# A front in pieces of one token tile, stack transfers issued by two engines, and row maxima placed by small matmuls

## The edit

The first half's front works per token tile: x comes in three transfers (tile 0, tile 1, half 1), the third behind the weights of q and k, and normalisation, transposes and the first half's projection follow these pieces. `mid` goes from ScalarE to VectorE. Slots 3 and 5 of half 0 are issued by ScalarE between its other steps. Each transfer still moves a whole slot. The maxima of tile 0 reach the stack by 16 small matmuls that write partitions 96 to 98 of a bank, and four copies by ScalarE; tile 1's go in two turns instead of one. v's bias is added when the transposed attention is copied out, in place of a product with the projection's weights. VectorE fills half of the rows of ones. The steps of all engines are put in a new order.

```diff
 PE_STEPS = """
-    warm0.0-9 hT0 warm1.0-2 qk0.0-3 hT1 qk1.0 v0 qk1.1-3 v1 bv0 max0.0-3 max1.0-2 turn0.0 max1.3-7 max2.0
-    exp0.0-1 max2.1-2 turn1.0 exp0.2 max2.3 pv0.0 max2.4 exp0.3 max2.5 pv0.1 max2.6 pv0.2 max2.7 pv0.3 max2.8
...
+    warm0.0-9 hT0 warm1.0-2 hT1 qk0.0 qk0.2 qk0.1 qk0.3-4 qk0.6 qk0.5 qk0.7 hT2 qk1.0 qk1.2 qk1.1 v0 qk1.3 v1
+    max0.0-1 max1.0-3 row0.0 max0.2-3 row0.1 max1.4 exp0.0 max1.5 exp0.1 max1.6 row0.2 max1.7 max2.0 turn1.0
+    row0.3 pv0.0 max2.1 exp0.2 max2.2 pv0.1 max2.3 exp0.3 max2.4 pv0.2 max2.5 exp1.0 max2.6 turn1.1 pv0.3 max2.7
...
 ACT_STEPS = """
-    hT0 hi0.0-1 mid0.0 hi0.2 mid0.1 hi0.3 hT1 mid0.2-3 v0 hi1.0-2 mid1.0-1 hi1.3 mid1.2 v1 mid1.3 turn0.0
...
+    hT0 hT1 hi0.0 hi0.2 hi0.1 hi0.3 hT2 hi1.0 stack0.3 hi1.2 hi1.1 stack0.5 v0 hi1.3 v1 row0.0-1 exp0.0-1 row0.2
...
 DVE_STEPS = """
-    lnh0 h0 lnh1 h1 rest0.0-3 rest1.0-2 v0 rest1.3 bv0 max0.0-3 max1.0-7 max2.0-5 rmu0 max2.6-9 norm0.0
...
+    lnh0 lnh1 h0 h1 lnh2 rest0.0 h2 rest0.2 rest0.1 mid0.0 mid0.2 rest0.3 mid0.1 mid0.3 rest1.0 rest1.2 rest1.1
+    v0 mid1.0 rest1.3 mid1.2 mid1.1 rmu0 mid1.3 max0.0-1 max1.0-3 max0.2-3 max1.4-7 max2.0-9 norm0.0 max2.10-14
...
 SP_STEPS = """
-    stack0.0-1 stack0.3-4 stack0.2 stack0.5 stack1.0-1 stack1.3-4 stack1.2 stack1.5 rows0.0 rows1.0 rows2.0-1
-    wmix0 rows3.0-3 store0.0 store1.0 store2.0 store3.0-1"""
+    stack0.0-1 stack0.4 stack0.2 stack1.0-1 stack1.3-4 stack1.2 stack1.5 rows1.0-1 rows2.0-1 wmix0 rows3.0-3
+    store0.0 store1.0 store2.0 store3.0-1"""
...
+    FRONT = [(0, 1), (1, 2), (2, 4)]
...
-    TURNS = [1, 1, 2, 4]
+    TURNS = [2, 2, 2, 4]
+    ROWED = (0,)
...
+            load_x(0)
+            load_x(1)
             sp.dma_start(wqk_sb[:], w_qk).then_inc(wqk_loaded, 16)
             sp.dma_start(columns_sb[:], columns).then_inc(columns_loaded, 16)
+            load_x(2)
...
-                        mm = pe.matmul(qk_bank[c][:, 0:HS], wqk_sb[:, i, tile(c)], hT[:, i, half(t)],
-                                       start=(i == 0), stop=(i == NF - 1))
+                        pe.wait_ge(hT_ready, piece + 1 + (i if t else 0))
+                        mm = pe.matmul(qk_bank[col][:, (first - t * TPH) * P:(end - t * TPH) * P], wqk_sb[:, i, tile(col)],
+                                       hT[:, i, first * P:end * P], start=(i == 0), stop=(i == NF - 1))
...
-                if step == "bv":
...
+                if step == "row":
...
+                    for e in range(GH):
+                        mm = pe.matmul(row_bank[n % 2][KROWS:MROWS, tile(e)], parts_of_head(t, c * GH + e), ident_b[:],
+                                       start=True, stop=True)
+                    mm.then_inc(row_ps, 1)
...
+                if step == "stack":
+                    stack_slot(act, t, c)
+
+                if step == "row":
+                    n, i, first = row_groups.index((t, c)), c * GH // HPF, c * GH % HPF
+                    act.wait_ge(row_ps, on_pe["row", t, c])
+                    act.activation(stack[KROWS:MROWS, t // TPH, first:first + GH, 0, i, tile(t % TPH)],
+                                   row_bank[n % 2][KROWS:MROWS, :].rearrange("p (h q) -> p h q", h=GH), ACT.Copy).then_inc(row_in, 1)
...
-                    act.activation(attnT[:, t].rearrange("p i q -> p (i q)")[:, features(t, c)],
-                                   attnT_bank(t, c)[:, features(t, c)], ACT.Copy).then_inc(attnT_ready, 1)
+                    for i in feature_range(t, c):
+                        last = act.activation(attnT[:, t, i], attnT_bank(t, c)[:, tile(i)], ACT.Identity,
+                                              bias=bv_columns[:, i:i + 1])
+                    last.then_inc(attnT_ready, 1)
...
+                if step == "mid":
+
+                    dve.wait_ge(rest_ready, on_dve["rest", t, c])
+                    dve.tensor_copy(parts[:, t, c // NF * PARTS + 1, c % NF], rests[:, t, c]).then_inc(mid_ready, 1)
```

More of the change, by code:

```diff
@@ new lines @@
+    row0.3 pv0.0 max2.1 exp0.2 max2.2 pv0.1 max2.3 exp0.3 max2.4 pv0.2 max2.5 exp1.0 max2.6 turn1.1 pv0.3 max2.7
+    exp1.1 max2.8 exp1.2 max2.9 heads0.0 max2.10 exp1.3 max2.11 pv1.0 turn2.0 exp1.4 max2.12 exp1.5 max2.13
+    attnT0.0 max2.14 exp1.6 max2.15 exp1.7 max3.0 proj0.0 max3.1 exp2.0-1 max3.2 turn2.1 pv1.1-3 max3.3 exp2.2-3
+    max3.4 heads1.0 exp2.4 max3.5 exp2.5 max3.6 exp2.6 yT0.0 max3.7 exp2.7 max3.8 exp2.8 pv2.0 turn3.0 max3.9
+    exp2.9-10 max3.10 pv2.1 turn3.1 exp2.11 max3.11-12 k0.0 exp3.0 max3.13 exp3.1 max3.14 turn3.2 exp3.2 max3.15
@@ new lines @@
+    exp3.3 pv2.2-3 turn3.3 exp3.4-5 r0.0 heads2.0 exp3.6-7 w0.0 attnT2.0 attnT1.0 exp3.8-9 pv3.0 exp3.10 proj1.0
+    exp3.11-12 proj2.0 exp3.13-14 pv3.1 yT1.0 exp3.15 pv3.2-3 heads3.0 yT2.0 heads3.1 k1.0 attnT3.0-1 proj3.0-1
+    r1.0 k2.0 w1.0 yT3.0-1 r2.0 w2.0 k3.0-3 r3.0-1 w3.0-3"""
+ACT_STEPS = """
+    hT0 hT1 hi0.0 hi0.2 hi0.1 hi0.3 hT2 hi1.0 stack0.3 hi1.2 hi1.1 stack0.5 v0 hi1.3 v1 row0.0-1 exp0.0-1 row0.2
+    turn1.0 row0.3 exp0.2-3 exp1.0 turn1.1 heads0.0 exp1.1-3 turn2.0 exp1.4-5 attnT0.0 exp1.6-7 exp2.0 turn2.1
+    exp2.1 heads1.0 exp2.2-8 yT0 turn3.0 exp2.9-10 turn3.1 exp2.11 exp3.0-1 turn3.2 relu0.0 exp3.2-3 sq0
+    heads2.0 turn3.3 exp3.4-6 r0 exp3.7 attnT1.0 exp3.8-10 attnT2.0 exp3.11-14 yT1 exp3.15 heads3.0-1 yT2
+    attnT3.0-1 relu1.0 sq1 r1 relu2.0 col3 sq2 am3.0-3 r2 relu3.0-1 r3"""
@@ L98, in block_program @@
     NQK = 2 * NF
+    FRONT = [(0, 1), (1, 2), (2, 4)]
+    HT_READS = [1, 2, 2 + NF]
     MAX_HEADS = [S // ((t + 1) * P) for t in range(NT)]
@@ L114, in block_program @@
     on_pe, on_act, on_dve, on_pool = (counted(order) for order in (pe_steps, act_steps, dve_steps, pool_steps))
-    maxima = [(t, c) for t in range(NT) for c in range(MAX_CHUNKS[t])]
-    exps = [(t, c) for t in range(NT) for c in range(EXP_CHUNKS[t])]
-    turns = [(t, r) for t in range(NT) for r in range(TURNS[t])]
+    maxima = [(t, c) for step, t, c in pe_steps if step == "max"]
+    exps = [(t, c) for step, t, c in pe_steps if step == "exp"]
+    turns = [(t, r) for t in range(NT) for r in range(TURNS[t]) if t not in ROWED]
+    row_groups = [(t, g) for t in ROWED for g in range(NG)]
     with ExitStack() as ctx:
@@ L201, in block_program @@
             [pv_bank, turn_bank], [exp_bank[0], exp_bank[1]], pv_bank, [turn_bank, exp_bank[0]])
-        x_loaded = [sem(f"x_loaded{f}") for f in range(HALVES)]
+        x_loaded = [sem(f"x_loaded{n}") for n in range(len(FRONT))]
         wqk_loaded, wv_loaded, wproj_loaded, wmix_loaded = (
@@ L301, in group_parts, with parts_of_head @@
             return max_parts[:, t, r * PARTS * heads:(r + 1) * PARTS * heads]
+        def parts_of_head(t, h):
+            r = h * TURNS[t] // H
+            i = h // HPF - feature_tiles(t, r)[0]
+            by_part = group_parts(t, r).rearrange("p (i s h) -> p i s h", i=len(feature_tiles(t, r)), s=PARTS)
+            return by_part[:, i, :, h % by_part.shape[3]]
         def reads_of(t):
@@ L315, in rows_of, with part_ready, stack_slot @@
             return slice(HD * PAIRED + c - PAIRED, KROWS, len(SLOTS) - PAIRED)
[L317 to L325, removed]
+        def part_ready(queue, f, side, part, i):
+            c = side * NF + i
+            if part == 0:
+                queue.wait_ge(hi_ready, on_act["hi", f, c])
+            elif part == 1:
+                queue.wait_ge(mid_ready, on_dve["mid", f, c])
+            else:
+                queue.wait_ge(low_ready, on_pool["low", f, c])
+        def stack_slot(queue, f, slot):
+            of_queries, of_keys = SLOTS[slot]
+            for i in range(NF):
+                part_ready(queue, f, 0, of_queries, i)
+                part_ready(queue, f, 1, of_keys, i)
+            both = parts[:, f, of_queries:PARTS + of_keys + 1:PARTS + of_keys - of_queries]
+            queue.dma_start(stack[rows_of(slot), f], both).then_inc(stack_loaded[f], 16)
         def difference(engine, t):
@@ L340, in _, with load_x @@
         def _(sp):
-            sp.dma_start(x_sb[:, 0:TPH], x[half(0)].rearrange("(n p) d -> p n d", p=P)).then_inc(x_loaded[0], 16)
-            sp.dma_start(x_sb[:, TPH:NT], x[half(1)].rearrange("(n p) d -> p n d", p=P)).then_inc(x_loaded[1], 16)
+            def load_x(n):
+                first, end = FRONT[n]
+                sp.dma_start(x_sb[:, first:end], x[first * P:end * P].rearrange("(n p) d -> p n d", p=P)).then_inc(x_loaded[n], 16)
+            load_x(0)
+            load_x(1)
             sp.dma_start(wqk_sb[:], w_qk).then_inc(wqk_loaded, 16)
             sp.dma_start(columns_sb[:], columns).then_inc(columns_loaded, 16)
+            load_x(2)
             sp.dma_start(wproj_sb[:], w_proj).then_inc(wproj_loaded, 16)
@@ L353, in _ @@
                 if step == "stack":
[L355 to L359, removed]
+                    stack_slot(sp, t, c)
                 if step == "rows":
@@ L387, in _ @@
                 if step == "hT":
+                    first, end = FRONT[t]
                     pe.wait_ge(h_ready, on_dve["h", t, 0])
```

(77 more changed lines are left out.)

56 lines of the change are left out of this document (22 added, 34 removed).

## The computation

```python
x = x + attention(layernorm(x))       # 16 heads of 16, causal, softmax; heads 0 to 2 weigh a region of the keys by 1.6
x = x + channel_mix(layernorm(x))

def attention(h):
    q, k, v = split(h @ W_qkv + b_qkv)
    p = softmax(causal(q @ k.T / sqrt(16)))
    p[0:3] = renormalised(p[0:3] * region)
    return concat_heads(p @ v) @ W_proj + b_proj

def channel_mix(y):
    y_prev = y shifted by one token
    r = sigmoid((mu_r * y + (1 - mu_r) * y_prev) @ W_r)
    k = (mu_k * y + (1 - mu_k) * y_prev) @ W_k
    return r * (square(relu(k)) @ W_v)
```

## Where the time went without the edit

| what | value |
|---|---|
| time, median of 3 runs | 87.12 us (84.66 to 87.16) |
| time of the profiled execution | 84.37 us |
| its span, slowest core | 82.6 us (cores 80.7 to 82.6) |
| TensorE matmul busy | 73.6 us, 89% |
| VectorE busy | 53.5 us, 65% |
| ScalarE busy | 46.7 us, 57% |
| GpSimd busy | 32.5 us, 39% |
| chain that ended last | PE 67%, DVE 12%, POOL 7%, DMA 4%, issue 4%, ACT 3% |

### Its profile

The page is one execution under the profiler, slowest core; times in us unless marked ns, Lnnn a source line. Parts: engine busy times, 40 slices in busy tenths (PEclk is TensorE's granted clock), DMA queues, the critical chain, the costliest instruction groups (busy, mean ns, idle before and its releaser), DMA issues.

```text
span 82.6 us, 2172 instructions; the slowest of 8 cores (80.7 to 82.6 us)
## 1 busy us (share of the span) xinstructions
PE 73.6 (89%) x802; PEld 58.5 (71%) x802; DVE 53.5 (65%) x163; ACT 46.7 (57%) x104; POOL 32.5 (39%) x89
## 2 busy tenths in 40 slices
PE   1995998899987878999999997999999999899950
PEld 1994986888864535577878765858888797796940
DVE  0058325108399998999999997666073667965860
ACT  6981239458500106558965964589779863636410
POOL 5851306602633607735783486153330562020000
PEclk9999999999999999999999999999999999999999
DMA  0957400399657920000000460000001000000112
GB/s 10 269 129 256 156 6 0 72 243 303 196 137 197 326 66 0 5 5 8 3 4 11 98 283 9 0 1 1 0 9 63 0 0 8 0 4 0 63 63 64
DMA packets 5368, 6.35 MB, mean 77 GB/s; under 512 B 750, under 2 KB 4590, under 8 KB 5358
## 3 DMA queue, kind: packets, MB, share of 16 engines
q1 hardware_dynamic: 5358, 6.22, 26.8%
HBM read 2.50 MB, written 0.52 MB: 37 GB/s over the span
## 4 chain that ended last, share of the span: by engine, by line
PE 67%; DVE 12%; POOL 7%; DMA 4%; issue 4%; ACT 3%; POOLq 0%
PE pv_bank L505 10%; PE exp_bank L484 9%; DVE neg_max L759 8%; PE max_bank L447 5%; DMA x_sb<-x 4%; PE exp_bank L418 4%; PE turn_bank L379 3%; PE front_bank L406 3%; PE front_bank L539 2%; PE pv_bank L406 2%; PE back_bank L582 2%; PE front_bank L597 2%; PE turn_bank L406 2%; PE back_bank L406 2%; PE max_bank L451 2%
## 5 line engine op out<-in xcount | busy, mean ns | idle before, releaser
L644 ACT ACTIVATE probs<-exp_bank 128x512 f32<-128x512 f32 x40 | 22.2, 596 | 9.0 <-PE exp_bank L484 8.8
L769 DVE CUSTOM_DVE_ANT_0 masked_scores<-max_bank,causal 128x384 bf16<-128x384 f32 (+1 forms) x32 | 19.0, 621 | 2.9 <-PE max_bank L447 2.2
L447 PE MATMUL max_bank<-stack 96*128 96x256 bf16 (+1 forms) x48 | 14.2, 312 | 1.4 <-DVE neg_max L759 1.2
L484 PE MATMUL exp_bank<-stack 99*128 99x128 bf16 x160 | 14.4, 219 | 0.0
L918 POOL TENSOR_SCALAR_AFFINE_SELECT probs<-probs 128x512 f32<-128x512 f32 (+2 forms) x17 | 10.4, 618 | 8.1 <-ACT probs L644 8.0
L484 PEld LDWEIGHTS exp_bank<-stack 99*128 99x128 bf16 x160 | 10.7, 97 | 2.9 <-issue 0.4
L505 PE MATMUL pv_bank<-probs,values 128*32 128x128 f32 x288 | 10.9, 277 | 0.5 <-POOL probs L918 0.4
L505 PEld LDWEIGHTS pv_bank<-probs,values 128*32 128x32 f32 x288 | 7.1, 109 | 2.6 <-POOL probs L918 1.1
L887 POOL TENSOR_TENSOR parts<-rests,parts 128x256 bf16<-128x256 f32 x8 | 5.3, 672 | 9.1 <-ACT parts L633 9.1
L837 POOL TENSOR_TENSOR rstd<-veps,minus_half 128x1 f32<-128x1 f32 (+1 forms) x6 | 3.7, 609 | 11.9 <-DVE veps L712 11.9
L447 PEld LDWEIGHTS max_bank<-stack 96*128 96x128 bf16 x48 | 4.7, 97 | 5.1 <-DVE neg_max L759 2.2
(11 more groups left out here) (151 smaller groups left out, 138.0 us busy)
## 6 DMA issues: line engine op xcount, KB each, us to landing
stack<-parts SPq DMA_DIRECT2D x12, 256.0 KB, 3.6
wmix_sb<-w_mix SPq DMA_DIRECT2D x1, 768.0 KB, 5.0
x_sb<-x SPq DMA_DIRECT2D x2, 256.0 KB, 3.4
wqk_sb<-w_qk SPq DMA_DIRECT2D x1, 512.0 KB, 7.0
out<-out_sb SPq DMA_DIRECT2D x3, 128.0 KB, 1.7
wproj_sb<-w_proj SPq DMA_DIRECT2D x1, 256.0 KB, 7.2
wv_sb<-w_v SPq DMA_DIRECT2D x1, 256.0 KB, 7.2
bproj_sb<-b_proj SPq DMA_DIRECT2D x1, 128.0 KB, 7.1
```

The source lines that it names most:

```text
L447: mm = pe.matmul(ps[:, e * w:e * w + halves * HS].rearrange("p (f k) -> p f k", f=halves), tokens_of(0, h, KROWS, t), keys_of_halves(h, KR ...
L484: mm = pe.matmul(exp_bank[n % 2][:, tile(b)], tokens_of(1, h, MROWS, kt), tokens_of(0, h, MROWS, t), start=True, stop=True)
L644: act.activation(probs[:, t % 2, c * S:(c + 1) * S], exp_bank[(EXP_BASE[t] + c) % 2][:], ACT.Exp, scale=SCALE)\
L769: dve.tensor_tensor_reduce(masked_scores[:, h % 4, 0:w], max_bank[n % 2][:, e * w:(e + 1) * w], causal[:, S - w:S], -1.0, -NEVER, ALU.add, ...
```

## A guess before measuring

TensorE's queue was taken to bound the front, VectorE's start of the maxima moving the end almost one for one. 84.4 - 1.9 - 0.4 = 82.1 us, rounded up to 82.3 for double bias copies; range 80.4 to 85.2.

## On the chip

The edit cost 4.4% of the run time.

| | before | after |
|---|---|---|
| time, median of 5 runs | 87.12 us (84.66 to 87.83) | 88.87 us (87.9 to 89.82) |
| ratio of comparable runs | | 1.0435, 95% interval 1.0323 to 1.0546 |
| time of the profiled execution | 84.37 us | 87.90 us |
| its span, slowest core | 82.6 us (cores 80.7 to 82.6) | 85.9 us (cores 82.6 to 85.9) |
| VectorE's first maximum, slowest core | 23.20 us | 24.96 us |

The kernel is about 4% slower. The last two rows hold the whole loss of the slowest core: 1.76 + 1.55 = 3.3 us.

What follows compares the result with a forecast made beforehand.

Steps and rivals of the forecast that it cites:

- TensorE's own part: Front on TensorE: projection about 1 us forward, bias product's 0.86 us gone; together the maxima start some 1.9 us sooner.
- The step that failed: Stack of half 0: should be there for maxima at about 21 us; splits some 1 us sooner, landing 3.6 us after issue.
- The strongest way to the other side: Casts in VectorE's queue and ScalarE's waits before two stack transfers delay the stack 2 us: 84.9 us; no separate chance given.
- Tile 0's rows: From split to first exp matmul: about 1.2 us instead of 3.9, letting TensorE do exp work while idle; 0.4 us gained.

## Afterwards

### Why the prediction was wrong

The forecast was 82.3 us and faster; the kernel takes 88.87 us, and 1.0435 (1.0323 to 1.0546) of its time before.

**The main cause.** The front's matmuls were done sooner, but the stack of half 0, six transfers of the parts of q and k of the first 256 tokens, came later, and TensorE, which before had never stood still ahead of the maxima, waited up to 3.8 us for it. Around the end of that wait its granted clock fell to half (1.2 GHz) for 3.4 to 10.2 us on six of eight cores. On the slowest core the first maximum began at 24.96 us instead of 23.20, and from there to the end it took 60.97 us instead of 59.42: 3.3 us together. The second part is the clock's: cores of the same execution that kept the full clock took 58.8 us, those with 6.8 us of half clock 60.3 and 60.7, those with 10.2 us 61.0 to 61.3. With the whole wait filled by matmuls that compute nothing, nine of ten undisturbed cores kept the clock, and the two that were traced took 58.7 us; with the wait empty 2 of 40 cores had a mean clock of 0.995 or more, in five executions of the changed kernel.

**TensorE's own part was right, and not the limit.** The prediction had the maxima start 1.9 us sooner, as the projections began earlier and the bias product was gone. On the slowest core TensorE ended the front with the product for v at 20.1 us, where it had lasted to 22.5.

**The step that failed** was that the stack would be there: "the splits of half 0 end some 1 us sooner, and a transfer lands 3.6 us after its issue". The splits, which make the parts that the transfers carry, ended 0.9 us sooner on the slowest core (15.6 us instead of 16.5), but no sooner in the median of the cores (15.6 both times), as from the second on they stand on VectorE behind the normalisation of half 1, whose x now comes last. The last of the half's six transfers was even issued 2.3 us sooner on the slowest core (16.08 instead of 18.42), 1.5 in the median. But it landed 7.8 us after its issue, not 3.6, which was the figure of transfers issued 0.7 to 1.2 us apart on one queue, with no instruction packet among them. The half was there at 22.2 to 23.8 us instead of 20.2 to 22.0. That there was no margin could be read: before, the half's last issue at 18.42 and 3.6 us to its landing made 22.0, half a microsecond ahead of the first max matmul. A path that ends 0.5 us ahead of the critical one was taken for free.

**What made the transfers late.** Each of the six transfers counts 16 landings, 96 in all, and two things slow them. One is the second queue. With all transfers issued by SyncE again, 0.7 us apart as before, the 93rd landing came 6.2 to 6.8 us after the second issue; the kernel before has 6.5 to 6.6, the changed kernel 6.3 to 7.9. With two of the six put on ScalarE's queue in the kernel before, and with that the order of issue changed, the half came at 23.6 to 24.2 us on four of eight cores, and the kernel took 86.75 us beside 83.88 to 84.06. It is not the whole cause: with one queue the changed kernel's last landing still came at 23.3 to 25.9 us on the cores of usual clock, as its last three landings lagged by 2.8 to 3.8 us. The Trainium skill's "DMA: Bandwidth & Descriptors", section "Issuing engines are not separate DMA queues", says that transfers from different engines run on the same 16 transfer engines and interleave. These runs agree for the last landing, which was late with one queue and with two.

The other is a fetch of TensorE's own program. One 16 KB packet, 1.1 to 1.4 us long in the changed kernel, began behind the half before (21.2 to 23.7 us) and in its midst after (15.5 to 20.3), and the last three landings then came 0.9 to 1.8 us behind the rest instead of 0.0 to 0.1. With 26 small matmuls more ahead of the front of the kernel before, which moved the packet into its transfers, the half took 5.2 to 5.8 us from its first transfer's landing to the last instead of 4.2 to 4.3, and all eight cores waited. With the packet moved out of the way in the changed kernel, which two cores of one run show, the lag was 0.11 and 0.15 us, and from the second issue to the last landing it took 7.1 us instead of 8.6 and 8.3. So the fetch is worth about 0.9 to 1.6 us. Why the lag was 2.3 to 3.8 us in some traces of other chips, where the packet itself took 0.9 to 1.6 us, stays open, and so does what half 1's transfers cost, which now run beside the end of half 0. The Trainium skill's "Runtime: NRT & Kernel Launch", section "Instruction fetch mechanics", says that an engine's program comes in blocks of 16 KiB, 256 instructions, by a queue of its own, at a cost that is mostly hidden. The packets here are of that size and come at every 212 to 305 instructions of TensorE (core 0 of the kernel before); the cost was not hidden where a data transfer that everything waited for ran at the same time, and there the measurement decides.

**The strongest way to the other side** that the prediction named had the stack held up by the casts on VectorE and by the waits around ScalarE's transfers, at 84.9 us. It named the right place, the stack, but not what happened: the half's last issue came 1.5 us sooner in the median, and the landings behind it were late. That its 2 us come near the 1.8 on the slowest core is luck. It also left out the clock, 1.5 to 2.5 us on five cores, and the range ended at 85.2 us.

**Tile 0's rows**, the way of the maxima of the first token tile into the stack, were counted at a gain of 0.4 us for a path of 1.2 us in place of 3.9. From the start of the split's last instruction to the first exp matmul it was 4.1 us before (26.82 to 30.96; 3.9 from the instruction's end), and is 5.0 on the slowest core (27.38 to 32.39) and 3.1 on one with the full clock (26.16 to 29.25), as the small matmuls stand in TensorE's queue behind maxima. So the 1.2 us were too little on both. The back as a whole still gained 0.6 us at full clock, 58.8 instead of 59.4; how much of it is the rows' was not separated.

### What to carry to other kernels

When work ahead of a join is cut, write down when each of its other inputs arrives: what ends half a microsecond ahead of the critical path is the next bound, and a landing time read off one order of issue need not hold in another (3.6 us became 7.8 here). An empty wait of TensorE ahead of dense work can cost twice, once as waiting and again as a half clock, as it did here on six of eight cores, so a front that is done early and then waits can lose to one that is busy to the end.

### What was not expected of the hardware

- One instruction packet of 16 KB holds up the last landings of a transfer that is spread over all engines: 0.9 to 1.8 us between the 93rd and the 96th of a half's landings with the packet amidst them, 0.0 to 0.1 without, and up to 3.8 on another chip. In the kernel before, adding 26 matmuls far ahead of it was enough to move it there.
- The half clock came in stretches of 3.4, 6.8 and 10.2 us on cores of one execution of the changed kernel. A wait of 3.7 us was followed by 3.4 us of it, waits of 2.7 and 3.8 by 6.8, and waits of 2.5, 2.8 and 3.8 by 10.2; one of 2.2 us by none. So the length of the wait alone does not tell what it costs.
- Two slots on a second queue made a half's first 93 landings slower, not faster: 6.7 to 8.3 us after the second issue where five slots were issued over 2.6 to 2.7 us with two queues, 6.2 to 6.8 over 2.9 us or more with one.
- A float32 matmul of 64 columns in the warm-up took as long as one of 128 (8.80 us for forty, 0.22 each, against 4.52 for twenty, 0.23 each); the loads of 128 columns of weights that go with the forty took 8.61 us.
